# A decoder layer on one core: three moves in the order of its routing work

## The chip, the cores and the metric

The kernel runs on one core of one Trainium2 chip. The metric is the device time of one execution in microseconds (us); the runs' median is taken. Before the change it is 916.27 us (3 runs, 916.19 to 916.81). The engines are TensorE (PE in the profile), VectorE (DVE), ScalarE (ACT), GpSimd (POOL) and SyncE (SP); SP here does nothing but issue DMAs.

## What is computed

16 batches of 100 tokens, 128 wide, go through one post-norm decoder layer: a gated linear attention, a cross attention to 1444 context rows for each batch, and a mixture of 8 experts of which each token takes two.

```python
x = _layernorm(x + attn(x, ...))
x = _layernorm(x + xattn(x, ctx_1024, ctx_1024, ...))   # softmax over 1444 keys, 16 heads
# expert part
logits = flat_x @ Wr
top_vals, top_idx = jax.lax.top_k(logits, 2)
rw = softmax(top_vals)
h = silu(flat_x @ Wg[e]) * (flat_x @ Wu[e])              # 512 hidden, for the two experts e of a token
out = sum over the two of rw * (h @ Wd[e]) * 12 ** -0.5
x = _layernorm(x + out)
```

## The kernel before

**Phases.** The cross attention runs batch by batch, in 18 phases numbered from -2 to 15. Phase p takes the scores, the exponentials and the value products of batch p in 24 steps, prepares batch p+2 (context, keys), finds the row maxima of batch p+1 and finishes batch p-1. In a phase TensorE's order is written out: each step has its score matmuls (L1701), one or two "maximum units" (L1685, L1678: a product whose row maximum VectorE takes, L1387), sometimes a "fill" from a table, and on odd steps the value products (L1718). All fills use one PSUM bank, so a fill waits until the one before it has been read. There are two banks for maximum units, so TensorE can be at most two units ahead of VectorE's reductions. When all 39 units of a batch are reduced, VectorE turns the maxima into rows (mrow, L1394), and only then GpSimd's place_max (L700 to L708) makes the queries of the next batch.

**Routing of the first twelve batches.** It lies in phase 14. ROUTING says at which step TensorE does which fill: X0 to X2 transpose the normed tokens (L1517), L0 makes the logits (L1523, followed on VectorE by the comparison of the experts), P0 counts places (L1532, L1535, followed on VectorE by count_tiles, place_rows and list_rows, whose last instruction writes `slot`, L1362). ROWS_AT and EXP_AT place ScalarE's part; routing_weights on VectorE comes a step after EXP_AT. With the slots GpSimd scatters the tokens' rows to DRAM, one indirect DMA for each batch and choice (L802), 24 in all. GpSimd's order is fixed: wait for the slots, two scatters, place_max, ten scatters; in phase 15 the gate of batch 14 and twelve scatters.

**Expert tiles.** The sorted rows make 40 tiles of 128 rows: 26 (group 0, the first twelve batches) and 14 (group 1, the last four). In tile i, TensorE multiplies (up: 24 matmuls L1510 to L1512; down of tile i-2: 12 matmuls L1793 to L1795) and turns the rows of tile i+2 (L1763). VectorE copies the gate and up weights of tile i+1 (L1419) and forms hh (L1429); ScalarE makes silu, the rounded half hhi (L1045) and copies the result out (L1052); the low half hlo = hh - hhi is formed by GpSimd (L865) or by VectorE (L1435), as low_by_vector(i) says. SP's order in tile i is: load the rows of tile i+5 (L569), load the down weights of tile i+1 (L581), store the result of tile i-2 (L588). The load of tile 26, the first of group 1, waits until all 8 scatters of the last four batches have landed (rows_out[1]); in SP's order it comes in tile 21.

**Routing of the last four batches.** It lies in the first tiles. PE_AT, ACT_AT and DVE_AT give the tile of each piece: Y, G, O finish the last batch, N norms the four batches (VectorE, L1161, tile 6), X transposes them, L, R, S are logits and comparison, E the exponential, P, Q, U the places and slots, W and V the weights. From tile SCATTER_FROM on GpSimd issues their 8 scatters, two for each tile, and VectorE forms hlo in these four tiles.

**The end.** When the results of tiles 0 to 25 are stored, GpSimd gathers them with 24 indirect DMAs (L808). In the code it then forms hlo of the last tile, 39, waits for all stores and gathers group 1 with 8 more, with the inverse square root of group 0 (L872) after the fourth. VectorE adds each block of four batches (add_experts, L1443 to L1450) once its gathers have landed, then norms.

Of the kernel before, what the change touches and what calls it, by code (L numbers as in the profile page):

```python
# [31 lines left out]
P = 128  # L32
# [1 line left out]
EPS = 1e-5  # L34
STEPS = 24
MX_EARLY = 16
EXP_AT = 10
CLEAR_AT = 9
ROWS_AT = (2, 4, 6)
MX_FROM = 15  # L40
GATE_AT = ((-2, 17), (-2, 21), (-1, 2), (-1, 6))
MX_UNTIL = 15
# [8 lines left out]
         15: "G0", 18: "O0", 19: "V0", 22: "V1", 23: "V2"}  # L51


ROUTING = {1: "X0", 3: "X1", 5: "X2", 8: "L0", 13: "P0"}
STAGE_OF = {"T": "A", "K": "A", "V": "B", "Y": "D", "G": "D", "O": "D", "X": "R", "L": "R", "P": "R"}
AHEAD = {"A": 2, "B": 1, "C": 0, "D": -1, "R": 0}

# [6 lines left out]
def fill_at(u, has):  # L64

    if u in FILLS and STAGE_OF[FILLS[u][0]] in has:
        return FILLS[u]
    return ROUTING.get(u) if "R" in has else None

# [70 lines left out]
def decoder_layer(nc, t, out, comb_dram):  # L140
    B, N, D = t["x"].shape
    S = t["ctx_1024"].shape[1]
    H, DH = 16, 8
    E = t["L0_ffn_Wr"].shape[1]
# [35 lines left out]
    NT = len(TILES)  # L180
# [44 lines left out]
        for p in range(max(B - peeled, 2), B):  # L225
            phase((p // 2, p % 2), stages(p, B))

    PE_AT = {0: "Y", 2: "G", 3: "O", 7: "X", 9: "L", 13: "P"}
    ACT_AT = {2: "G", 7: "X", 8: "B", 11: "E"}
    DVE_AT = {0: "Y", 3: "O", 6: "N", 9: "L", 10: "R", 11: "S", 13: "P", 14: "Q", 15: "U", 21: "W", 22: "V"}  # L230
    POOL_AT = {0: "Y", 4: "N", 9: "B"}
    SCATTER_FROM = 16
    SCATTER_TO = SCATTER_FROM + SIZES[1]
    GATHER_FROM = SLOTS[0] + LAG + 1

    def low_by_vector(i):

        return SCATTER_FROM <= i < SCATTER_TO or GATHER_FROM <= i < NT - 1

    def low_count(by_vector, i):  # L240

# [23 lines left out]
    with ExitStack() as ctx:  # L265
        def sb(name, shape, dt=F32, stack=ctx):
            return stack.enter_context(nc.sbuf_tensor(name, shape, dt))
# [46 lines left out]
        X1 = sb("X1", [N, B, P])  # L314
        X2 = sb("X2", [N, B, P])
# [18 lines left out]
        R = sb("R", [P, 6, P + H], stack=first)  # L334
# [84 lines left out]
        G = sb("G", [N, B, 2, D], stack=late)  # L419
# [207 lines left out]
        def _(pool):  # L627
# [234 lines left out]
            def low_hidden(i):  # L862

                pool.wait_ge(hhi_done, i + 1)
                nc.gpsimd.tensor_tensor(hlo[i % HS][:, :], hh[i % HS][:, :], hhi[i % HS][:, :], ALU.subtract)\  # L865
                  .then_inc(hlo_done, 1)
# [7 lines left out]
            for i in range(SLOTS[0] + LAG + 1):  # L874
# [6 lines left out]
                if POOL_AT.get(i) == "B":  # L881
                    low_rows(EARLY)
                if i == SCATTER_FROM:
                    pool.wait_ge(rows_lo, TB)
                    pool.wait_ge(placed, 2)
                if SCATTER_FROM <= i < SCATTER_TO:
                    for c in range(2):
                        scatter(1, SPLIT + i - SCATTER_FROM, c)
            for j in range(HS):
                pool.wait_ge(eo_stored[j], 16 * len(range(j, SLOTS[0], HS)))  # L890
            for b in range(SPLIT):
                for c in range(2):
                    gather(0, b, c)
            low_hidden(NT - 1)
            for j in range(HS):
                pool.wait_ge(eo_stored[j], 16 * len(range(j, NT, HS)))
            for b in range(SPLIT, B):
# [8 lines left out]
        def _(act):  # L906
# [84 lines left out]
            def phase(batch, has):  # L991
                for u in range(STEPS):
# [7 lines left out]
                    if name and name[0] in "TKVGX":  # L1000
                        other = later(batch, AHEAD[STAGE_OF[name[0]]])
                        if not prepared(name, num(other)):
                            read_work(name, other)
                    if "R" in has and u in ROWS_AT:
                        high_rows(ROWS_AT.index(u))
                    if "R" in has and u == EXP_AT:
                        exponentials(0)
# [48 lines left out]
            for i in range(NT):  # L1056
# [4 lines left out]
                if i >= LAG:  # L1061
                    copy_out(i - LAG)
                if ACT_AT.get(i) == "G":
                    read_work("G0", last_batch)
                if ACT_AT.get(i) == "X":
                    src = final.filled(act, "x2T")
                    nc.scalar.activation(X2T[:, 0:TW], src[:, 0:TW], ACT.Copy).then_inc(final.reader("x2T"), 1)
                if ACT_AT.get(i) == "B":
                    high_rows(EARLY)
                if ACT_AT.get(i) == "E":  # L1070
                    exponentials(1)
# [5 lines left out]
        def _(dve):  # L1077
# [230 lines left out]
            def routing_shares(g):  # L1308

                blk, n = BLOCKS[g], SIZES[g]  # L1310
                for c in range(2):
                    nc.vector.scalar_tensor_tensor(picked[c][:, 0:n, :], rank[:, blk, :], float(c), ex[:, blk, :],
                                                   ALU.is_equal, ALU.mult)
                dve.drain()
                for c in range(2):
                    nc.vector.reduce_sum(WT[:, c, blk], picked[c][:, 0:n, :], AXL.X)
                dve.drain()
                for c in range(2):
                    nc.vector.tensor_tensor(WT[:, c, blk], WT[:, c, blk], rsm[:, 1, blk], ALU.mult)
# [45 lines left out]
            def phase(batch, has):  # L1365
                for u in range(STEPS):
# [30 lines left out]
                    if 0 <= k < KT // 2 and (not isinstance(batch[0], int) or 3 <= num(batch) + 3 < B):  # L1397
                        context_stats(later(batch, 3), (2 * k, 2 * k + 1))
                    if "R" in has and u == EXP_AT + 1:
                        routing_weights(0)  # L1400
# [31 lines left out]
            def low_hidden(i):  # L1432

                dve.wait_ge(hhi_done, i + 1)
                nc.vector.tensor_tensor(hlo[i % HS][:, :], hh[i % HS][:, :], hhi[i % HS][:, :], ALU.subtract)\  # L1435
                  .then_inc(hlo_made, 1)
# [30 lines left out]
            for i in range(NT):  # L1467
                if i + 1 < NT:
                    copy_weights(i + 1)
                if i and low_by_vector(i - 1):  # L1470
                    low_hidden(i - 1)
                hidden(i)
                if DVE_AT.get(i) in ("Y", "O"):
                    read_work(DVE_AT[i] + "0", last_batch)
                if DVE_AT.get(i) == "N":
                    block_norm(X2, EARLY, 2 + 2 * TB).then_inc(x2_done, 1)
                if DVE_AT.get(i) == "L":
                    copy_logits(1, final.filled(dve, "logits"), final.reader("logits"))
                if DVE_AT.get(i) == "R":
                    compare_experts(1)  # L1480
                if DVE_AT.get(i) == "S":
                    count_experts(1)
                if DVE_AT.get(i) == "P":
                    count_tiles(1, final.filled(dve, "place"))
                if DVE_AT.get(i) == "Q":
                    place_rows(1, final.filled(dve, "place"), final.reader("place"))
                if DVE_AT.get(i) == "U":
                    list_rows(1)
                if DVE_AT.get(i) == "W":
                    routing_weights(1)  # L1490
                if DVE_AT.get(i) == "V":
                    routing_shares(1)
            for k in range(EARLY):
                add_experts(k, range(BPB * k, BPB * k + BPB))
            last_variance(0)
# [11 lines left out]
        def _(pe):  # L1507
# [293 lines left out]
            for i in range(NT):  # L1801
                up(i)
                if PE_AT.get(i) in ("Y", "G", "O"):
                    fill_work(PE_AT[i] + "0", last_batch)
                if PE_AT.get(i) == "X":
                    pe.wait_ge(w_read, w_at("O0", B - 1) + 1)
                    pe.wait_ge(x2_done, TB)
                    transpose_x2(final.start(pe, "x2T"), EARLY).then_inc(final.filled_sem, 1)
                if PE_AT.get(i) == "L":
                    logits(final.start(pe, "logits"), BLOCKS[1]).then_inc(final.filled_sem, 1)  # L1810
                if PE_AT.get(i) == "P":
                    positions(final.start(pe, "place"), 1).then_inc(final.filled_sem, 1)
# [27 lines left out]
```

## Time and profile before

| | us |
|---|---|
| median of the runs before | 916.27 |
| the profiled execution, own time | 916.97 |
| its span, first to last instruction | 915.0 |
| outside the span | 1.97 |
| phase 14 (routing of the first twelve batches) | about 680 to 734 |
| phase 15 | about 734 to 754 |
| expert tiles on TensorE | 761.4 to 889.6 |
| gathers on GpSimd | 854.5 to 904.9 |
| last norm on VectorE ends | 911.85 |

Times in rows are counted from the start of the span. An entry such as [3.50 <-DVE X L1161] at a row's end says that the engine sat idle for 3.50 us before the instruction and which instruction released it. "issue" means that the profile shows nothing that it waited for.

### The profile page before, as it was taken

Reading aid. Unit: us, or ns where it says so; the run is one execution under the profiler, and the core shown is the slowest. Engines: PE = TensorE matmul, PEld = TensorE weight load, DVE = VectorE, ACT = ScalarE, POOL = GpSimd, SP = SyncE. Lnnn points to the kernel's source line nnn. Section 1 sums busy time; section 2 is a strip of 40 time slices with the busy share of each in tenths; the row PEclk is TensorE's granted clock in tenths of the full one; section 3 lists DMA queues with packets and bytes.
Section 4 is the critical chain, followed back from the end, with each engine's and each line's share of the span. In section 5 each row is a group of like instructions: output and inputs, shape, how many; then the busy total and the mean of one; then the engine's idle time right before and its main releaser. Section 6 shows DMA issues by size and latency. Waiting matters only on the chain.

```text
span 915.0 us, 22741 instructions
## 1 busy us (share of the span) xinstructions
PE 715.5 (78%) x8175; PEld 407.3 (45%) x8175; DVE 647.2 (71%) x1426; ACT 539.0 (59%) x904; POOL 547.2 (60%) x708
## 2 busy tenths in 40 slices
PE   5674658789988888898888888888976885778740
PEld 3563323344434444444444444443433435778740
DVE  5659865787787787877877877878686514676674
ACT  3230302388787787787787877877863584566520
POOL 5777831264667767768676656457635373545665
PEclk9766765699999999999999999999996697999975
DMA  5000055416242453552655432533422013334442
GB/s 148 33 0 2 0 114 89 82 34 106 87 73 79 72 123 95 82 113 66 120 104 165 77 82 57 91 67 52 82 81 37 13 35 102 122 126 152 151 127 54
DMA packets 59809, 75.42 MB, mean 82 GB/s; under 512 B 7907, under 2 KB 44099, under 8 KB 59715
## 3 DMA queue, kind: packets, MB, share of 16 engines
q1 hardware_dynamic: 56642, 70.82, 34.0%
q0 software_dynamic: 3072, 3.30, 1.4%
q8 instruction: 65, 1.06, 0.5%
q14 instruction: 30, 0.24, 0.1%
HBM read 43.24 MB, written 20.35 MB: 69 GB/s over the span
## 4 chain that ended last, share of the span: by engine, by line
PE 50%; DVE 19%; issue 11%; POOL 10%; DVEq 3%; POOLq 2%; ACT 2%; DMA 1%; SPq 1%; ACTq 0%
PE PS L1718 14%; PE PS L1685 12%; DVE mxs L1387 11%; PE PS L1510 4%; PE PS L1701 4%; POOL G L808 4%; PE PS L1511 3%; PE PS L1512 3%; POOL rows_dram L802 2%; PE PS L1548 2%; PE PS L1590 1%; PE PS L1607 1%; PE PS L1593 1%; DVEq L1390 1%; PE PS L1678 1%
## 5 line engine op out<-in xcount | busy, mean ns | idle before, releaser
L1387 DVE TENSOR_REDUCE mxs<-PS 128x1 f32<-128x481 f32 (+1 forms) x624 | 382.6, 651 | 128.7 <-PE PS L1685 119.1
L997 ACT ACTIVATE pr<-PS 128x800 f32<-128x800 f32 (+1 forms) x384 | 310.3, 837 | 114.6 <-PE PS L1701 112.6
L1685 PE MATMUL PS<-khi,qbd 64*128 64x481 f16 (+1 forms) x576 | 194.1, 390 | 72.1 <-DVE mxs L1387 68.2
L1718 PE MATMUL PS<-pr,vs 128*18 128x200 f32 x3072 | 171.1, 341 | 0.3 <-ACT pr L997 0.3
L1701 PE MATMUL PS<-qs,ks 57*128 57x200 f16 x1536 | 165.0, 253 | 2.4 <-ACT pr L997 2.3
L1685 PEld LDWEIGHTS PS<-khi,qbd 64*128 64x128 f16 x576 | 52.1, 94 | 175.5 <-DVE mxs L1387 135.7
L727 POOL TENSOR_TENSOR klo<-exact,khi 128x361 f16<-128x361 f32 x64 | 55.9, 875 | 93.7 <-ACT exact L926 93.7
L718 POOL TENSOR_TENSOR xlo<-exact,xhi 128x512 f16<-128x512 f32 (+1 forms) x48 | 52.7, 1100 | 90.5 <-ACT exact L918 90.5
L1718 PEld LDWEIGHTS PS<-pr,vs 128*18 128x18 f32 x3072 | 71.8, 98 | 58.0 <-issue 27.0
L1701 PEld LDWEIGHTS PS<-qs,ks 57*128 57x128 f16 x1536 | 68.2, 95 | 51.9 <-issue 31.2
L1510 PE MATMUL PS<-xT,wcur 128*128 128x128 f16 x320 | 57.4, 223 | 11.1 <-issue 9.8
L1511 PE MATMUL PS<-xT,wcur 128*128 128x128 f16 x320 | 57.3, 223 | 0.0
L1512 PE MATMUL PS<-xT,wcur 128*128 128x128 f16 x320 | 57.3, 223 | 0.0
L865 POOL TENSOR_TENSOR hlo<-hh,hhi 128x512 f16<-128x512 f32 x26 | 31.5, 1214 | 42.0 <-ACT hhi L1045 42.0
L1419 DVE COPY wcur<-W_all 128x2048 f16 x40 | 34.4, 860 | 25.9 <-issue 19.2
L1096 DVE BATCH_NORM_STATS2 cstat<-ct 128x6 f32<-128x128 f32 x192 | 44.5, 279 | 6.5 <-DMA ct<-in_ctx 6.5
L933 ACT ACTIVATE vs<-PS 128x512 f32<-128x512 f32 (+1 forms) x48 | 26.8, 558 | 34.3 <-PE PS L1512 34.3
L802 POOL DMA_INDIRECT rows_dram<-XB,slot x32 | 33.3, 1039 | 22.9 <-issue 21.8
L924 ACT ACTIVATE khi<-PS,kbias 128x361 f16<-128x361 f32 x64 | 36.1, 565 | 16.7 <-PE PS L1512 16.6
L1045 ACT ACTIVATE hhi<-hh 128x512 f16<-128x512 f32 x40 | 25.2, 630 | 35.2 <-DVE hh L1429 34.1
L675 POOL TENSOR_TENSOR xn<-ct,csm 128x1536 f32<-128x1536 f32 x16 | 44.1, 2754 | 2.5 <-issue 0.7
L671 POOL TENSOR_TENSOR ct<-ct,csm 128x1536 f32<-128x1536 f32 x16 | 44.0, 2753 | 2.3
(238 smaller groups left out, 1470.6 us busy)
## 6 DMA issues: line engine op xcount, KB each, us to landing
ks<-k_dram SPq DMA_DIRECT2D x192, 90.2 KB
ct<-in_ctx SPq DMA_DIRECT2D x16, 704.0 KB
wcur<-W_all SPq DMA_DIRECT2D x40, 256.0 KB
k_dram<-khi SPq DMA_DIRECT2D x16, 361.0 KB, 3.1
k_dram<-klo SPq DMA_DIRECT2D x16, 361.0 KB, 4.2
xt<-rows_dram SPq DMA_DIRECT2D x40, 64.0 KB, 2.0
eo_dram<-eo SPq DMA_DIRECT2D x40, 64.0 KB
wst<-in_L_ffn_Wg SPq DMA_DIRECT2D x8, 256.0 KB, 2.7
```

Source lines behind the costliest of these rows:

```text
L718: nc.gpsimd.tensor_tensor(xlo[s][:, cols], exact[:, cols], xhi[s][:, cols], ALU.subtract)\
L727: nc.gpsimd.tensor_tensor(klo[s][:, cols], exact[:, cols], khi[s][:, cols], ALU.subtract)\
L802: nc.gpsimd.indirect_dma_start(out=rows_dram[g][:, :], out_offset=bass.IndirectOffsetOnAxis(ap=slot[:, c, b:b + 1], axis=0), in_=rows, in_ ...
L997: nc.scalar.activation(pr[u % 4][0:w, :, :, :].rearrange("p g h q -> p g (h q)"), score[h][0:w], ACT.Exp, scale=SCALE).then_inc(exp_done, 1)
L1096: ins = nc.vector.bn_stats(cstat[s][0:w, k, :], ct[s][0:w, k, :])
L1387: nc.vector.reduce_max(mxs[s][:, tile, c:c + 1], mxp[unit_slot(s, unit)][:, 0:CHW[c]], AXL.X)\
L1510: nc.tensor.matmul(dst, hi, right_hi, start=start, stop=False, skip_group_check=not start)
L1511: nc.tensor.matmul(dst, hi, right_lo, start=False, stop=False, skip_group_check=not start)
L1512: return nc.tensor.matmul(dst, lo, right_hi, start=False, stop=True, skip_group_check=not start)
L1685: nc.tensor.matmul(dst, rows, khi[s][half, keys], start=True, stop=True).then_inc(mx_filled, 1)
L1701: last = nc.tensor.matmul(score[h][:, g, 2 * N * i:2 * N * i + 2 * N], ks[s][rows, r, P * kt:P * kt + P], qs[s][rows, r, :, :].rearrange(" ...
L1718: last = nc.tensor.matmul(pvp[32 * c:32 * c + 2 * VW, 2 * N * h:2 * N * (h + 1)], vs[s][:, place:place + 2, :].rearrange("p g i -> p (g i) ...
```

## The change

It edits tables and moves one step. The routing fills of the first twelve batches come 0 to 2 steps earlier in phase 14: X1 from step 3 to 2, X2 from 5 to 4, L0 from 8 to 7, P0 from 13 to 11, the exponential from 10 to 9. In the expert tiles every piece from X to V comes two tiles later, but ScalarE's rounding of the rows (B) stays at tile 8; the scatters move from tiles 16 to 19 to tiles 18 to 21, and with them the tiles whose hlo VectorE forms. The hlo of tile 39 moves from GpSimd, behind the 24 gathers, to VectorE, behind the last tile and ahead of add_experts.

```diff
-EXP_AT = 10
+EXP_AT = 9
-ROWS_AT = (2, 4, 6)
+ROWS_AT = (2, 3, 5)
-ROUTING = {1: "X0", 3: "X1", 5: "X2", 8: "L0", 13: "P0"}
+ROUTING = {1: "X0", 2: "X1", 4: "X2", 7: "L0", 11: "P0"}
-    PE_AT = {0: "Y", 2: "G", 3: "O", 7: "X", 9: "L", 13: "P"}
-    ACT_AT = {2: "G", 7: "X", 8: "B", 11: "E"}
-    DVE_AT = {0: "Y", 3: "O", 6: "N", 9: "L", 10: "R", 11: "S", 13: "P", 14: "Q", 15: "U", 21: "W", 22: "V"}
+    PE_AT = {0: "Y", 2: "G", 3: "O", 9: "X", 11: "L", 15: "P"}
+    ACT_AT = {2: "G", 8: "B", 9: "X", 13: "E"}
+    DVE_AT = {0: "Y", 3: "O", 6: "N", 11: "L", 12: "R", 13: "S", 15: "P", 16: "Q", 17: "U", 23: "W", 24: "V"}
-    SCATTER_FROM = 16
+    SCATTER_FROM = 18
     def low_by_vector(i):
-        return SCATTER_FROM <= i < SCATTER_TO or GATHER_FROM <= i < NT - 1
+        return SCATTER_FROM <= i < SCATTER_TO or GATHER_FROM <= i < NT
# GpSimd, after the 24 gathers of group 0
-            low_hidden(NT - 1)
# VectorE, after its last tile, ahead of add_experts
+            low_hidden(NT - 1)
```

TensorE in phase 14, from the last matmul of P0 (L1535) to the last maximum units (L1678); + stands in the new kernel only:

```order
 L1535 MATMUL PS<-SEL,ones 100x8
 L1718 MATMUL PS<-pr,vs 18x200 x8
+L1685 MATMUL PS<-khi,qbd 128x481
+L1701 MATMUL PS<-qs,ks 128x200 x4
+L1685 MATMUL PS<-khi,qbd 128x481
+L1701 MATMUL PS<-qs,ks 128x200 x4
+L1685 MATMUL PS<-khi,qbd 128x481
+L1718 MATMUL PS<-pr,vs 18x200 x8
 L1678 MATMUL PS<-khi,qrest 128x482
 L1701 MATMUL PS<-qs,ks 128x200 x4
```

Two steps with three maximum units and one set of value products now stand behind P0; before they stood ahead of it.

GpSimd in the expert tiles, from the rounding of the last four batches' rows (L793) to their scatters (L802); in brackets what an instruction waits for:

```order
 L793 TENSOR_TENSOR XB<-X,XB 100x4x128 [waits rows_hi]
-L865 TENSOR_TENSOR hlo<-hh,hhi 128x512 [waits hhi_done] x6
+L865 TENSOR_TENSOR hlo<-hh,hhi 128x512 [waits hhi_done] x8
 L802 DMA rows_dram<-XB,slot 1792x256 [waits placed,rows_lo]
 L802 DMA rows_dram<-XB,slot 1792x256 x7
```

The eight scatters stand two tiles later.

GpSimd at the end, the gathers of group 0 and the first ones of group 1 (L808):

```order
 L808 DMA G<-eo_dram,slot 100x128 [waits eo_stored2,eo_stored3,eo_stored1,eo_stored0]
 L808 DMA G<-eo_dram,slot 100x128 x23
-L865 TENSOR_TENSOR hlo<-hh,hhi 128x512 [waits hhi_done]
 L808 DMA G<-eo_dram,slot 100x128 [waits eo_stored2,eo_stored3,eo_stored1,eo_stored0]
 L808 DMA G<-eo_dram,slot 100x128 x3
```

The subtraction of tile 39 has left GpSimd's queue; the wait for the stores of group 1 follows the 24 gathers at once.

## Rows read from the trace of the kernel before

**Rows 1.** Timeline of GpSimd, phase 14: start of place_max (start, duration, what, [idle]).

```profile
723.50 0.22 POOL L700 TENSOR_TENSOR qless<-qrows,mrow 128x16 f16<-128x16 f16 x1 [0.23 <-DVE mrow L1394]
```

**Rows 2.** Timeline of TensorE, phase 14 and the first expert matmul.

```profile
696.85 2.29 PE L1523 MATMUL PS<-Wr,X2T 128*100 128x8 f32 x24
...
708.63 0.58 PE L1685 MATMUL PS<-khi,qbd 64*128 64x481 f16 x1 [8.21 <-DVE mxs L1387]
...
710.47 1.54 PE L1718 MATMUL PS<-pr,vs 128*18 128x200 f32 x16
...
720.50 1.15 PE L1678 MATMUL PS<-khi,qrest 128*128 128x481 f16 x2 [3.00 <-DVE mxs L1387]
...
761.42 0.40 PE L1763 MATMUL PS<-ident,xt 128*128 128x128 f16 x2 [7.46 <-DMA xt<-rows_dram]
```

**Rows 3.** Timeline of VectorE, phase 14: the reading of the fill ahead of the logits.

```profile
694.88 0.49 DVE L1239 TENSOR_TENSOR y<-PS,rden 100x32 f32<-100x32 f32 x4
```

**Rows 4.** Busy time by stretch: PE, PEld, DVE, ACT, POOL, granted clock, DMA share, GB/s.

```profile
709.00:724.00 15.00, 11.92 (x98) 5.16 (x97) 11.28 (x35) 5.12 (x8) 2.76 (x4) 0.50 0.03 7
```

**Rows 5.** Timeline of TensorE, tile 7: the transposes of the last four batches.

```profile
786.67 0.85 PE L1517 MATMUL PS<-ident,X 100*128 100x100 f32 x4 [3.50 <-DVE X L1161]
```

**Rows 6.** Timeline of VectorE: hh of tiles 7, 9, 25, 26.

```profile
787.05 0.68 DVE L1429 TENSOR_TENSOR hh<-sg,PS 128x512 f32<-128x512 f32 x1
...
794.11 0.68 DVE L1429 TENSOR_TENSOR hh<-sg,PS 128x512 f32<-128x512 f32 x1
...
840.57 0.69 DVE L1429 TENSOR_TENSOR hh<-sg,PS 128x512 f32<-128x512 f32 x1
...
842.61 0.69 DVE L1429 TENSOR_TENSOR hh<-sg,PS 128x512 f32<-128x512 f32 x1
```

**Rows 7.** Line L1419, VectorE's weight copies: ns minimum, median, maximum.

```profile
L1419 DVE COPY wcur<-W_all x40: 678/695/1687, 750.2 to 875.4; 128x2048 f16 x40
```

**Rows 8.** Timeline of GpSimd: last scatter, first gathers of both groups, tile 39.

```profile
827.32 1.02 POOL L802 DMA_INDIRECT rows_dram<-XB,slot  x1 [0.30 <-issue]
...
854.48 1.06 POOL L808 DMA_INDIRECT G<-eo_dram,slot  x1 [4.18 <-DMA eo_dram<-eo]
...
886.88 1.17 POOL L865 TENSOR_TENSOR hlo<-hh,hhi 128x512 f16<-128x512 f32 x1
892.31 1.01 POOL L808 DMA_INDIRECT G<-eo_dram,slot  x1 [4.26 <-DMA eo_dram<-eo]
```

**Rows 9.** Scatters and gathers, from issue to landing.

```profile
DMA to landing us min/median/max: 2.6/2.7/4.2
```

**Rows 10.** Timeline of SP: load of tile 26, store of tile 25, down weights of 35 and 39.

```profile
830.82 0.39 SPq L569 DMA_DIRECT2D xt<-rows_dram  x1
...
849.91 0.61 SPq L588 DMA_DIRECT2D eo_dram<-eo  x1
...
869.97 0.64 SPq L581 DMA_DIRECT2D wcur<-W_all  x1
...
879.57 0.64 SPq L581 DMA_DIRECT2D wcur<-W_all  x1
```

**Rows 11.** The longest wait of SP between 819 and 850: total, times, longest (us).

```profile
SPq L588 <- ACT eo L1052: 1.9, 1, 1.9
```

**Rows 12.** Timeline of TensorE: down of tile 35 and of tile 39.

```profile
873.55 0.23 PE L1793 MATMUL PS<-wcur,hhi 128*128 128x128 f16 x1 [0.55 <-DMA wcur<-W_all]
...
888.15 0.27 PE L1793 MATMUL PS<-wcur,hhi 128*128 128x128 f16 x1 [6.98 <-POOL hlo L865]
```

**Rows 13.** Timeline of VectorE: hlo of tile 38, the adding of the first blocks.

```profile
878.02 0.69 DVE L1435 TENSOR_TENSOR hlo<-hh,hhi 128x512 f16<-128x512 f32 x1 [0.70 <-ACT hhi L1045]
...
879.28 2.35 DVE L1443 SCALAR_TENSOR_TENSOR X<-G,WT,X 100x128 f32<-100x128 f32 x8
...
888.54 2.35 DVE L1443 SCALAR_TENSOR_TENSOR X<-G,WT,X 100x128 f32<-100x128 f32 x8 [1.68 <-DMA G<-eo_dram,slot]
...
892.38 0.17 DVE L1455 TENSOR_SCALAR RSTD<-MV 100x12 f32<-100x12 f32 x1
```

## Prediction

> **What bounds the kernel now.** I read the chain that ended last first. From phase 14 on it has four legs, and each was then read in the timelines of its engines.
>
> Leg 1: the maxima of phase 14 and the scatters. GpSimd does two scatters, then place_max, then the other 22. place_max starts only 0.23 us after the second scatter, and what releases it is the turned maxima, not the slots [rows 1]. So two arms meet there. The 22 scatters then run without a break to 758.2, and TensorE has idled 7.46 us when the first rows arrive at 761.42 [rows 2]. Whatever moves place_max moves the start of the expert tiles.
>
> Leg 2: the tiles up to 25, whose last store releases the first gather. SP loads tile 26 at 830.82 and stores tile 25 at 849.91 [rows 10], and between 819 and 850 its longest wait is 1.9 us, at the beginning [rows 11]. So SP's own queue sets the pace there, 19.09 us from that load to that store, and the first gather follows at 854.48 [rows 8].
>
> Leg 3: 24 gathers on GpSimd, from 854.48 to 886.86, (886.88 - 854.48) / 24 = 1.35 us each [rows 8].
>
> Leg 4: hlo of tile 39 on GpSimd, TensorE's last products at 888.15 after 6.98 us of idling [rows 12], copy, store, and only then the next gather, at 892.31 [rows 8]. That is a hole of 5.45 us in the gathers. The other eight gathers and the last norms follow.
>
> **Part one: routing sooner in phase 14.** The slots get ready some 2 us sooner. That is worth nothing by itself: the two scatters end sooner, but place_max still waits for the maxima, and the 22 scatters stand behind place_max. What counts is when the last maximum is turned, and TensorE and VectorE decide that together.
>
> The logits may start when VectorE has read the fill ahead of them, at 694.88 + 0.49 = 695.37 [rows 3], not at 696.85 [rows 2]: 1.48 us sooner. VectorE's comparison follows, and TensorE's wait of 8.21 us [rows 2] ends 1.48 us sooner, at 707.15. But one step pair less now stands ahead of the logits: one unit, one score and unit pair and one set of value products come behind them. There TensorE is granted 0.50, its 1.2 GHz level [rows 4]. A set of value products takes 1.54 us, and one unit and two pairs took 710.47 - 708.63 = 1.84 us [rows 2], so two thirds of that with one set is 2.7 us. The last unit comes 2.7 - 1.5 = 1.2 us later. The wait behind P0, 3.00 us [rows 2], stays: VectorE's counting is as long as before, and two units is all that TensorE has in advance. I take 0.1 off, since TensorE has a little more to do in that wait. Sum: **+1.1 us**.
>
> Bounds: the change puts about 4.4 us of TensorE's work behind P0's wait (one unit 0.5 and the 1.84 and 1.54 of rows 2, then half a microsecond for the last unit). At the full level that would be 2.1 less: -1.0. If the logits gain only 1.1, it is +1.5.
>
> **Part two: the last batches' chain two tiles later.** It removes a wait: TensorE stood 3.50 us for the norm before it could transpose, in tile 7 [rows 5]. But VectorE is inside that norm itself, and its hh of tile 7, 787.05 [rows 6], stays where it is. Ahead of L there are now four tiles from there without routing, where there were two (787.05 to 794.11, with the wait). A tile without routing takes 842.61 - 840.57 = 2.04 us [rows 6]. So hh of tile 11 comes at 787.05 + 4 x 2.04 + 0.85 for the transposes [rows 5] + 0.35 until TensorE is back in step = 796.4. L, R, S, E, P, Q and U then take what they took. The slots, and all eight scatters, come 796.4 - 794.11 = 2.3 us later.
>
> Who waits for that: SP, with all that is behind it in its queue. The last scatter was issued at 827.32 [rows 8] and landed 2.7 us later [rows 9], at 830.0; SP came to the load of tile 26 at 830.82 [rows 10]. So 0.8 us were spare, and SP stood for nothing. Now SP gets there earlier (the chain's slow tiles lie two places further back), and the rows later: it will stand for about 5 us, with the down weights of tile 22 and the store of tile 19 behind it. Measured on the clock, the load of tile 26 comes 2.3 - 0.8 = 1.5 us later, and the same queue work follows it up to the store of tile 25 (19.09 us). Sum: **+1.5 us**, carried into the first gather.
>
> Bounds: with only 0.5 for transposes and restart hh of tile 11 is at 795.7, so +0.8. A weight copy takes 0.695 us at the median but up to 1.687 [rows 7]. If that happens in all four tiles, each takes 1.0 more: 787.05 + 4 x 3.04 = 799.2, so 5.1 - 0.8 = +4.3. If the last scatter lands after 4.2 us [rows 9] as well, +5.8. W and V at tiles 23 and 24 I cost at nothing: SP's queue hides them, as it is late there already.
>
> The Trainium skill's page "SBUF — State Buffer" (section "Who interferes with whom") says that a VectorE copy in its two-port mode and a GpSimd instruction shut each other out for a whole instruction, and that issue order decides which of them waits. By that rule a tile costs 2.04 or 3.04 according to who starts first, in all four tiles ahead of L; the spread in rows 7 fits it, though that row doesn't show which GpSimd instruction stood beside which copy.
>
> **Part three: hlo of tile 39 on VectorE.** The instruction takes 0.69 us there, and for tile 38 VectorE waited 0.70 for ScalarE before it [rows 13]. add_experts then starts at 879.28 + 1.39 = 880.7 in place of 879.28. A block takes 892.38 - 888.54 = 3.84 us [rows 13], so two blocks end at 888.4, and the third could not start before its gather landed, 888.54. The cover is thin, 0.2 us; beyond it each tenth goes to the variance and so to GpSimd's power.
>
> TensorE's last products then wait for the down weights. Those of tile 35 were issued at 869.97 [rows 10] and taken at 873.55 after a wait for that DMA [rows 12], 3.58 us; those of tile 39 are issued at 879.57 [rows 10], so 883.15. From the last products to the next gather it took 892.31 - 888.15 = 4.16 us, so the store lands for a gather at 887.3, when GpSimd has just ended its 24th at 886.86 and needs its 0.3 between two. The next gather comes at 887.3, 5.0 us sooner. Four gathers of 1.35 end at 892.7, and the variance is ready at 892.38 + 0.17, so the power fits in. I take **-4.8 us**, 0.2 off for the four semaphore waits. Bounds: -5.1 (the gap is 0.3) to -2.8: if the store takes as long to a gather as that of tile 25, 854.48 - 849.91 = 4.57, it comes at 883.15 + 1.75 (products to 889.6 in the table, 1.45, and 0.3 for the copy) + 4.57 = 889.5.
>
> **Sum.** +1.1 + 1.5 - 4.8 = -2.2 us. Against the profiled execution's own 916.97 (its span of 915.0 and 1.97 around it, which stay) this is 914.8; that execution lies 0.7 above the median of the runs, so in the runs' terms 916.27 - 2.2 = **914.1**. What a measurement of this kernel can tell from no change is about 0.2%, 1.8 us, so the forecast lies just outside it.
>
> **Rivals.**
> Slow tiles, no visible change. Each of the four tiles ahead of L costs 3.04; B = +4.3, sum +0.6: 916.9. For it: copies of up to 1.687 occur. Against: 840.57 to 842.61 is such a tile without one.
> A late last store, no visible change. Part three gives 2.8 only, sum -0.2: 916.1. For it: the 24th gather ends with less than 0.5 us to spare. Against: nothing but gathers is left on the DMA queues by then.
> Slower: SP stands at the load of tile 26 for scatters that land late. Slow inserted tiles and a landing of 4.2 give +5.8 there; sum +2.1: 918.4. It decides once that load comes more than 5.5 us later than 830.82, after 836.3. For it: that wait had 0.8 us to spare and its cause moves two tiles back. Against: the eight scatters' landing is 2.7 at the median.
> Faster still: TensorE at its full level behind P0, and tiles at 2.04 throughout. -1.0 + 0.8 - 4.8 = -5.0: 911.3. Against: TensorE stands idle for 8.21 us shortly before.
> That the change doesn't do what it says is part of the forecast already: sooner slots bring no sooner scatter but two.
>
> **Chances.** Forecast 38%, faster still 13%: faster by over 0.2% 51%. Slow tiles 26%, late store 12%: within 0.2% 38%. SP's wait 11%: slower. The range leaves out the slower case and the end of the faster one: 911.6 to 917.2. The forecast alone reaches from 912.4 to 914.4.
>
> **What would show it.** In the new profile: place_max released by mrow after an idle time of about 3 us on GpSimd, some 1 us later than 723.50; TensorE's first expert matmul near 762.5; no wait of TensorE for the norm in tile 7, and in its place a wait of SP for the scatters of about 5 us before the load of tile 26, which comes near 833.4 (1.1 + 1.5 later); first gather near 857; 24th and 25th gather less than 1 us apart; hlo of tile 39 on VectorE ahead of add_experts. Wrong it is if place_max starts before 723, if SP doesn't stand for those scatters, or if the gap between the two groups of gathers stays above 2 us.

## The result and the profile after

| | kernel before | kernel after |
|---|---|---|
| median of 18 runs each, us | 916.14 | 913.88 |
| lowest to highest, us | 912.81 to 917.84 | 910.95 to 915.99 |
| ratio, with its interval | 1 | 0.9976 [0.9966, 0.9986] |
| span of the profiled execution, us | 915.0 | 909.0 |

The forecast was -2.2 us (914.1); measured is -2.26 us (913.88). The two profiled spans differ by 6.0, over two and a half times as much as the medians: the profiled execution of the kernel after is its shortest one (910.95). So a term can't be read off one pair of traces. Below, times are counted from a mark that the change does not touch: VectorE's copy of `pvs` at the head of phase 14 (683.07 in the profile before, 681.24 in the one after). On ScalarE and VectorE line numbers are smaller by one than before.

Phase 14 on GpSimd, after (timeline: start, duration, what, [idle]); it answers to [rows 1]:

```profile
715.01 1.25 POOL L802 DMA_INDIRECT rows_dram<-XB,slot  x1 [10.16 <-issue]
716.56 1.00 POOL L802 DMA_INDIRECT rows_dram<-XB,slot  x1 [0.30 <-issue]
721.30 0.22 POOL L700 TENSOR_TENSOR qless<-qrows,mrow 128x16 f16<-128x16 f16 x1 [3.74 <-PE PS L1701]
...
737.03 0.46 POOL L734 TENSOR_TENSOR y<-y,vrow 100x128 f32<-100x128 f32 x1
```

The slots come sooner, and GpSimd then idles 3.74 us for the maxima, where about 3 was forecast. But place_max stands at 721.30, before 723, the point from which the prediction called itself wrong. And the gate (L734) is not waited for any more. Before, GpSimd waited 0.84 us for it, between the tenth and the eleventh of the 22 scatters:

```profile
740.10 0.45 POOL L734 TENSOR_TENSOR y<-y,vrow 100x128 f32<-100x128 f32 x1 [0.84 <-DVE y L1239]
```

TensorE in phase 14 and at the first expert matmul, after; it answers to [rows 2]:

```profile
692.01 2.29 PE L1523 MATMUL PS<-Wr,X2T 128*100 128x8 f32 x24 [0.45 <-DVE y L1238]
...
703.69 0.58 PE L1685 MATMUL PS<-khi,qbd 64*128 64x481 f16 x1 [8.11 <-DVE mxs L1386]
...
714.80 0.58 PE L1685 MATMUL PS<-khi,qbd 64*128 64x481 f16 x1 [3.12 <-DVE mxs L1386]
715.87 1.54 PE L1718 MATMUL PS<-pr,vs 128*18 128x200 f32 x16
...
758.46 0.40 PE L1763 MATMUL PS<-ident,xt 128*128 128x128 f16 x2 [8.23 <-DMA xt<-rows_dram]
```

The waits behind L0 and P0 stay (8.11 and 3.12, before 8.21 and 3.00), and the first set of value products behind P0's wait takes 1.54 us, the same as the set in [rows 2] that ran at half level. From the logits to place_max it is 29.29 us, before 26.65: 2.64 more, where the prediction has 1.1 + 1.48 = 2.58. What differs is the way to the logits: 10.77 us from the mark, before 13.78, so 3.0 us sooner and not 1.48.

The last batches' chain: VectorE's hh of tiles 7 to 11 (timeline), one weight copy, and GpSimd beside it:

```profile
784.07 0.67 DVE L1428 TENSOR_TENSOR hh<-sg,PS 128x512 f32<-128x512 f32 x1
...
786.78 0.69 DVE L1428 TENSOR_TENSOR hh<-sg,PS 128x512 f32<-128x512 f32 x1 [1.44 <-ACT sg L1037]
...
789.84 0.67 DVE L1428 TENSOR_TENSOR hh<-sg,PS 128x512 f32<-128x512 f32 x1
791.40 1.57 DVE L1418 COPY wcur<-W_all 128x2048 f16 x1 [0.88 <-PE PS L1795]
792.89 0.67 DVE L1428 TENSOR_TENSOR hh<-sg,PS 128x512 f32<-128x512 f32 x1
...
794.91 0.69 DVE L1428 TENSOR_TENSOR hh<-sg,PS 128x512 f32<-128x512 f32 x1 [0.38 <-ACT sg L1037]
```

```profile
791.25 1.16 POOL L865 TENSOR_TENSOR hlo<-hh,hhi 128x512 f16<-128x512 f32 x1 [1.89 <-ACT hhi L1044]
```

The four tiles take 2.71, 3.06, 3.05 and 2.02 us, together 10.84, where the prediction has 9.36 (4 x 2.04 + 0.85 + 0.35).

TensorE's wait of 3.50 us for the norm [rows 5] is gone, but most of its idle time there is not. Two other pauses stand in the new trace, and the profile names nothing that they wait for:

```profile
781.68 0.22 PE L1793 MATMUL PS<-wcur,hhi 128*128 128x128 f16 x1 [1.36 <-issue]
...
784.25 0.22 PE L1510 MATMUL PS<-xT,wcur 128*128 128x128 f16 x1 [1.74 <-issue]
```

In 17 us around the place TensorE is busy 12.46 us before (783 to 800) and 13.59 after (780 to 797), so only 1.1 us of idle time has gone.

SP at the load of tile 26 and the store of tile 25 (its longest wait from 815 to 850, then its timeline):

```profile
SPq L569 <- DMA rows_dram<-XB,slot: 3.5, 1, 3.5
```

```profile
826.24 0.33 SPq L588 DMA_DIRECT2D eo_dram<-eo  x1
830.18 0.32 SPq L569 DMA_DIRECT2D xt<-rows_dram  x1
...
848.83 1.22 SPq L588 DMA_DIRECT2D eo_dram<-eo  x1
```

SP stands for the scatters. From that load to that store it is 18.65 us, before 19.09 [rows 10].

GpSimd at the end, after; it answers to [rows 8]:

```profile
852.42 1.05 POOL L808 DMA_INDIRECT G<-eo_dram,slot  x1 [4.46 <-DMA eo_dram<-eo]
...
883.92 1.11 POOL L808 DMA_INDIRECT G<-eo_dram,slot  x1 [0.30 <-issue]
885.33 1.00 POOL L808 DMA_INDIRECT G<-eo_dram,slot  x1 [0.30 <-issue]
...
889.24 1.00 POOL L808 DMA_INDIRECT G<-eo_dram,slot  x1 [0.30 <-issue]
890.78 2.34 POOL L872 TENSOR_TENSOR RSTD<-RSTD,minushalf 100x12 f32<-100x12 f32 x1 [0.54 <-DVE RSTD L1454]
```

and VectorE there:

```profile
878.13 0.69 DVE L1434 TENSOR_TENSOR hlo<-hh,hhi 128x512 f16<-128x512 f32 x1 [0.70 <-ACT hhi L1044]
878.74 2.37 DVE L1442 SCALAR_TENSOR_TENSOR X<-G,WT,X 100x128 f32<-100x128 f32 x8
...
886.69 2.35 DVE L1442 SCALAR_TENSOR_TENSOR X<-G,WT,X 100x128 f32<-100x128 f32 x8 [0.36 <-DMA G<-eo_dram,slot]
...
890.52 0.17 DVE L1454 TENSOR_SCALAR RSTD<-MV 100x12 f32<-100x12 f32 x1
```

The hole between the 24th and the 25th gather is gone (0.30 idle). The third block still waits 0.36 us for its gather, so the hlo of tile 39 ahead of it costs nothing. New is a wait of 0.54 for the variance.

### The profile page after: what moved, and what is told of

It reads as the page before. It is cut to its first block, busy times and chain, and to the rows that moved or that the text cites. A ratio compares the mean times of both kernels' runs of the same rounds, so it can differ in the third digit from the quotient of the medians.

```text
span 909.0 us, 22741 instructions
## 1 busy us (share of the span) xinstructions
PE 718.3 (79%) x8175; PEld 409.9 (45%) x8175; DVE 646.5 (71%) x1427; ACT 539.9 (59%) x904; POOL 544.5 (60%) x707
## 4 chain that ended last, share of the span: by engine, by line
PE 48%; DVE 20%; issue 11%; POOL 10%; DVEq 4%; POOLq 2%; SPq 2%; DMA 2%; ACT 1%; ACTq 0%
PE PS L1718 14%; PE PS L1685 12%; DVE mxs L1386 11%; PE PS L1510 4%; PE PS L1701 4%; POOL rows_dram L802 3%; POOL G L808 3%; PE PS L1512 3%; PE PS L1511 3%; PE PS L1548 2%; PE PS L1607 1%; DVEq L1389 1%; PE PS L1678 1%; DVE X L1160 1%; PE PS L1590 1%
## 5 line engine op out<-in xcount | busy, mean ns | idle before, releaser
L1510 PE MATMUL PS<-xT,wcur 128*128 128x128 f16 x320 | 59.0, 226 | 10.9 <-issue 9.9
L1512 PE MATMUL PS<-xT,wcur 128*128 128x128 f16 x320 | 59.1, 226 | 0.0
L1511 PE MATMUL PS<-xT,wcur 128*128 128x128 f16 x320 | 59.1, 226 | 0.0
L865 POOL TENSOR_TENSOR hlo<-hh,hhi 128x512 f16<-128x512 f32 x25 | 29.5, 1182 | 43.7 <-ACT hhi L1044 43.7
L802 POOL DMA_INDIRECT rows_dram<-XB,slot x32 | 33.0, 1030 | 20.3 <-issue 19.2
```

What stands on the lines that cost most here:

```text
L802: nc.gpsimd.indirect_dma_start(out=rows_dram[g][:, :], out_offset=bass.IndirectOffsetOnAxis(ap=slot[:, c, b:b + 1], axis=0), in_=rows, in_ ...
L1510: nc.tensor.matmul(dst, hi, right_hi, start=start, stop=False, skip_group_check=not start)
L1511: nc.tensor.matmul(dst, hi, right_lo, start=False, stop=False, skip_group_check=not start)
L1512: return nc.tensor.matmul(dst, lo, right_hi, start=False, stop=True, skip_group_check=not start)
```

## The experiments

Each kernel was run beside the kernel before on the same chip, and the ratio is to that one; its medians there were 914.68 us for the four of the first group, 914.51 for the next four and 914.58 for the last four, which ran on another chip than the first eight. A difference in us below is worked out from the ratio, which is not exactly that of the two medians, so the two can differ by up to 1.1 us (918.16 - 914.68 is 3.5, where the ratio 1.0028 gives 2.6).

### Each part alone, and one and three together

The diffs are the parts of the diff above: the first three tables; the tables of the tiles with SCATTER_FROM; the move of low_hidden(NT - 1) with low_by_vector.

> Part one alone: the kernel before with the routing of the first twelve batches sooner in phase 14. The forecast's own term: +1.1 us, so 917.2 beside 916.1. Rival (the half-level stretch of TensorE ahead of the logits gets shorter by the change itself): -1.1 us, 915.0. In the profile, from VectorE's copy of pvs at the head of phase 14 to the logits: 13.8 us before, 10.8 after; the rival expects 10.8 here. A second rival, that this shorter stretch came by chance in the one profiled execution of the kernel after, expects 13.8 - 1.5 = 12.3. From the logits to place_max all three expect about 29.3 (26.65 before, 29.29 after).

Measured: 914.88 us, ratio 1.0000 [0.9987, 1.0013]. In its trace the logits come 12.32 us after the mark and place_max 41.53 (kernel before: 13.78 and 40.43). That is the second rival's number: the 3.0 us of the first trace were not the change's. place_max stands 1.1 later, just as forecast. But from place_max to the first expert matmul it is 37.40 us, before 37.92: the first matmul is only 0.58 later (78.93 and 78.35).

> Part two alone: the kernel before with the last batches' chain and scatters two tiles later. Forecast's term: +1.5 us, 917.6. Rival from the trace of the kernel after (the first gather 0.9 us later against the start of the expert tiles): +0.9, 917.0. A rival that the two tiles bring nothing at all, since SP makes the lost time good behind its wait: 0, 916.1. In the profile: SP waits 3 to 5 us for the scatters ahead of the load of tile 26, which comes about 1.5 to 2.3 us later against the first expert matmul (69.40 us in the kernel before), and TensorE's wait for the norm in tile 7 (3.50) is gone. Phase 14 as in the kernel before: 13.8 us from the copy of pvs to the logits; if 10.8 shows here, that stretch changes by chance.

Measured: 918.16 us, 1.0028 [1.0011, 1.0045], so +2.6 us. The wait of SP, and its load:

```profile
SPq L569 <- DMA rows_dram<-XB,slot: 5.6, 1, 5.6
```

```profile
828.20 0.61 SPq L588 DMA_DIRECT2D eo_dram<-eo  x1
834.51 0.32 SPq L569 DMA_DIRECT2D xt<-rows_dram  x1
```

TensorE's wait for the norm in tile 7 is gone, and SP stands 5.6 us in its place. The load comes 72.75 us after the first expert matmul, 3.35 later than before. Part two is a loss by itself, by the point a larger one than the 1.5 forecast (the interval reaches from 1.0 to 4.1). Phase 14 is as in the kernel before (13.64 us to the logits).

> Part three alone: the kernel before with hlo of tile 39 on VectorE. Forecast's term: -4.8 us, 911.3. By the trace of the kernel after: -4.4 (first to 25th gather 4.92 shorter, 0.52 given back as GpSimd's power waits for the variance), 911.7. A rival in which the medians' small difference of 2.3 us is this part's, because the last gathers and norms wait for something else: -2.3, 913.8. In the profile: 24th to 25th gather less than 1.7 us from start to start, hlo of tile 39 on VectorE, phase 14 with 13.8 us from the copy of pvs to the logits.

Measured: 911.65 us, 0.9966 [0.9953, 0.9979], so -3.1 us. In the trace the hole is gone (1.31 us from the 24th gather's start to the 25th's, before 6.45), and the power waits 0.78 us. From the first gather to the end of the last norm it is 52.68 us, before 57.37.

> Parts one and three, the last batches' chain left where it was. By the forecast's terms: +1.1 - 4.8 = -3.7, so 912.4, 1.5 below the kernel after (913.9). By the terms read in the trace of the kernel after: -1.1 - 4.4 = -5.5, 910.6. If the chain two tiles later is worth something after all (a gain that only shows with sooner gathers), this is no faster than the kernel after, 913.9 or more. In the profile: SP stands less than 1 us for the scatters ahead of the load of tile 26, TensorE stands about 3.5 us for the norm in tile 7; 10.8 us from the copy of pvs to the logits if that comes by the change, 12.3 if not.

Measured: 911.16 us, 0.9961 [0.9939, 0.9982], so -3.6 us. The point is below the kernel after (0.9976), but the two intervals overlap. Around the load of tile 26 SP waits 1.0 us at most, and not for scatters; 12.33 us to the logits, again the value of part one alone.

### What SP's wait is worth

```diff
# SP: in place of  if XS <= i + XS - 1 < NT: load_rows(i + XS - 1)
+                first = i + XS - 1
+                for j in ((first,) if first < SLOTS[0] else ((first - 2,) if first - 2 >= SLOTS[0] else ())):
+                    if XS <= j < NT:
+                        load_rows(j)
```

> The kernel after, but SP issues the loads of the rows of group 1 (tiles 26 to 39) two tiles later in its order, so that the down weights and stores that stood behind the wait for the last batches' scatters go ahead of it. Theory: part two costs 2.6 us because the load of tile 26 holds SP's queue (3.5 us of standing in the kernel after, 5.6 with part two alone); then this takes back about 2.6: ratio to the kernel before 0.9948 against 0.9976 of the kernel after; SP waits under 1 us for rows, and the first gather comes about 92.0 us after the first expert matmul instead of 94.0. Rival: the whole chain of tiles is late, not only SP's queue, and the tiles' own pace on TensorE and VectorE ends the leg: gain under 1 us, ratio 0.997 or above, first gather still near 94.

Measured: 910.55 us, 0.9952 [0.9933, 0.9971]: 2.2 us less than the kernel after by the points, where 2.6 was expected (the two intervals just overlap). In its trace SP's wait for the scatters is 0.9 us, and the first gather comes 90.23 us after the first expert matmul, where it was 93.96. The rival (tiles late, not SP) is out as far as that leg goes in this trace. But in that execution, one of the longer ones (912.40), most of it is lost again at the end:

```profile
879.68 1.00 POOL L810 DMA_INDIRECT G<-eo_dram,slot  x1 [0.30 <-issue]
884.93 1.08 POOL L810 DMA_INDIRECT G<-eo_dram,slot  x1 [4.24 <-DMA eo_dram<-eo]
```

The 24 gathers are done sooner than tile 39 is stored, and the hole is back, 4.24 us, with a DMA as its end: the store of tile 39, not the subtraction. That store is issued 124.65 us after the first expert matmul, in the kernel after 124.33: the end of the tiles did not come sooner with the first gather.

### What the slots are worth that come sooner

```diff
# GpSimd, phase 14, ahead of place_max; then behind it; then in phase 15
-                    scatter(0, 0, 0)
-                    scatter(0, 0, 1)
+                    for b in range(2):
+                        for c in range(2):
+                            scatter(0, b, c)
-                    for b in range(1, SPLIT // 2):
+                    for b in range(2, SPLIT // 2 + 1):
-                    for b in range(SPLIT // 2, SPLIT):
+                    for b in range(SPLIT // 2 + 1, SPLIT):
```

> The kernel after, but with four scatters ahead of place_max in GpSimd's order (in the 3.6 us in which it idles there), ten behind it and ten behind the gate, in place of 2, 10 and 12. Theory: the slots that come 5 us sooner are worth nothing only because the order of GpSimd leaves place_max ahead of the other scatters; then the last scatter and the first expert matmul come 2 x 1.29 = 2.6 us sooner, 75.7 to 76.3 us after the copy of pvs at the head of phase 14 where parts one and three alone gave 78.9; ratio about 0.9948. place_max stays where it is (41.5 us after that copy). Rival: the two more scatters delay place_max (they take 2.6 of 3.6 us idle) or the loads meet a later resource, and nothing is won: ratio 0.9976.

Measured: 910.71 us, 0.9955 [0.9940, 0.9970], 1.9 less than the kernel after by the points. Four scatters fit in front, and place_max is not delayed by them:

```profile
719.06 0.98 POOL L802 DMA_INDIRECT rows_dram<-XB,slot  x1 [0.30 <-issue]
721.10 0.22 POOL L700 TENSOR_TENSOR qless<-qrows,mrow 128x16 f16<-128x16 f16 x1 [1.06 <-DVE mrow L1394]
```

From place_max to the first expert matmul it is 34.79 us, in part one alone 37.40: 2.6 less, as expected. SP stands 5.6 us for the last batches' scatters here, in the two executions of the kernel after 3.5 and 6.0; whether a part of the 2.6 goes back to it is not shown.

> Parts one and three with the chain of the last batches where it was in the kernel before, and four scatters ahead of place_max (4, 10, 10). If the four scatters are worth 2.6 and part two's undoing 1.4 to 2.6: 0.9961 (parts one and three alone) less 0.0028, 0.9933. If the expert tiles wait for the norm of the last batches in tile 7 and cannot use an earlier start: 0.9961.

Measured: 907.65 us, 0.9921 [0.9902, 0.9940], so -7.2 us; expected was 0.9933. The expert tiles use the earlier start. The power in GpSimd's queue becomes the next wait:

```profile
885.44 1.00 POOL L808 DMA_INDIRECT G<-eo_dram,slot  x1 [0.30 <-issue]
888.72 2.34 POOL L873 TENSOR_TENSOR RSTD<-RSTD,minushalf 100x12 f32<-100x12 f32 x1 [2.28 <-DVE RSTD L1455]
```

> The kernel after with both edits: four scatters ahead of place_max, and SP's loads of group 1 two tiles later. If both are worth 2.6 us and add: ratio 0.992. If part two is no better than its undoing even when SP does not stand, this equals the version with parts one and three and four scatters ahead (0.9933); if it is better, TensorE's 3.5 us wait for the norm in tile 7 was worth something once SP is free.

Measured: 908.93 us, 0.9927 [0.9904, 0.9949]. With SP freed, part two gives what its undoing gives (0.9921), so the medians show no worth of TensorE's 3.50 us wait for the norm in tile 7 [rows 5], which part two removes. They do not show that it is worth nothing: in this trace the first gather comes 90.31 us after the first expert matmul, in the version before it 92.58, and then GpSimd stands 1.76 us for the store of tile 39 and 1.38 for the variance. These are one execution each, and SP's edit was not run with the old chain, so this stays open.

### The end, and three second executions

```diff
# GpSimd: behind the 32 gathers            # VectorE: adding ahead of the norms
-                if b == SPLIT + 1:
-                    last_power(0)
+            last_power(0)
             last_power(1)
...
-            for k in range(EARLY):
-                last_norm(0, range(BPB * k, BPB * k + BPB))
             for b in range(SPLIT + 2, B):
                 add_experts(EARLY + b - SPLIT, range(b, b + 1))
             last_variance(1)
+            for k in range(EARLY):
+                last_norm(0, range(BPB * k, BPB * k + BPB))
```

> Parts one and three, four scatters ahead of place_max (4, 10, 10), and GpSimd's inverse square root of the first twelve batches behind all 32 gathers, with VectorE adding the last two batches ahead of the norms of the first twelve. In the version without this last edit that root waited 2.28 us for the variance with four gathers behind it. Theory: VectorE's adding of the three blocks now sets when the variance is there, and the four gathers need not wait for it; from first gather to the end of the last norm 54.99 us becomes 52 to 53.5, ratio 0.989 to 0.991. Rival: the norms of the first twelve batches (3.2 us) now stand at the very end on VectorE and give it all back: 0.992, or slower.

Measured: 905.97 us, 0.9907 [0.9881, 0.9934], so -8.5 us, the fastest kernel here; the interval overlaps that of the version without the last edit. The eight gathers run without a break, and the root waits for nothing:

```profile
891.58 1.01 POOL L808 DMA_INDIRECT G<-eo_dram,slot  x1 [0.30 <-issue]
892.62 2.31 POOL L873 TENSOR_TENSOR RSTD<-RSTD,minushalf 100x12 f32<-100x12 f32 x1
896.02 1.03 POOL L873 TENSOR_TENSOR RSTD<-RSTD,minushalf 100x4 f32<-100x4 f32 x1 [1.09 <-DVE RSTD L1454]
```

From the first gather to the end of the last norm it is 50.95 us in place of 54.99, and to the last instruction 54.88 in place of 58.16. Of these 3.3 us the points show 1.3 (0.9907 and 0.9921, on two chips).

> Part three alone, looked at again, since its traces say -4.6 us and its medians -3.1. If the gain is the same in every execution, 24th to 25th gather is 1.3 to 1.4 us from start to start again. If it depends on how soon the first gather comes against the last store, an execution whose first gather is sooner than 91.9 us after the first expert matmul shows a larger gap, and one that is later does not.

One execution, 908.30 us. The gap is 1.42 us from start to start, the first gather 91.77 us after the first expert matmul, and from it to the end of the last norm 53.65. By the second theory 91.77, just under 91.9, should have come with a larger gap; it did not. No smaller gain showed, so the question it was run for stays open.

> The kernel after, looked at again. If the time from the copy of pvs to the logits differs from one execution to the next only because TensorE is granted its full level sooner or later, it is one of the values seen so far with part one: 9.6, 10.8 or 12.3 us, and place_max lies 38.8, 40.1 or 41.5 us behind the copy with it. If it hangs on the kernel's code, it is 10.8 again. SP waits 3 to 6 us for the scatters at the load of tile 26.

One execution, 913.97 us, close to the median. 12.29 us to the logits, and place_max 41.59 after the mark; SP waits 6.0 us.

```profile
724.25 0.22 POOL L700 TENSOR_TENSOR qless<-qrows,mrow 128x16 f16<-128x16 f16 x1 [3.74 <-DVE mrow L1393]
```

So the same kernel that showed 10.77 and 40.06 shows 12.29 and 41.59.

> The kernel before, looked at again. Three executions with the old order of phase 14 showed 13.6 to 13.9 us from the copy of pvs to the logits, and place_max 40.4 to 40.5 behind that copy. If the full level of TensorE comes sooner by chance here too, the logits come after 12 us or less; place_max then comes sooner as well, and part one's own effect is the difference between like cases, +1.1. If it is 13.8 again, the new order makes room for the sooner return.

One execution, 910.51 us. The logits come 11.38 us after the mark and place_max 38.03, 2.4 sooner than in the three others with the old order. So the sooner return of the level comes with either order.

## Why the level, and not the change, moved place_max in the first trace

In the profile after, TensorE's last long wait ahead of the logits ends at 682.42:

```profile
682.42 0.58 PE L1685 MATMUL PS<-khi,qbd 64*128 64x481 f16 x1 [2.47 <-DVE mxs L1386]
```

Busy time in three-microsecond stretches from 3 to 12 us behind the mark (PE, PEld, DVE, ACT, POOL, granted clock, DMA share, GB/s): the profile after, then the second execution of the same kernel.

```profile
684.24:687.24 3.00, 3.00 (x29) 1.21 (x27) 0.68 (x2) 2.27 (x4) 0.00 (x0) 0.50 0.50 75
687.24:690.24 3.00, 3.00 (x34) 1.54 (x31) 1.88 (x3) 2.60 (x4) 0.00 (x0) 0.70 0.53 83
690.24:693.24 3.00, 2.55 (x28) 1.85 (x25) 1.99 (x8) 1.72 (x3) 1.07 (x3) 1.00 0.54 84
```

```profile
685.66:688.66 3.00, 3.00 (x28) 1.21 (x27) 0.66 (x1) 2.27 (x4) 0.00 (x0) 0.50 0.49 69
688.66:691.66 3.00, 3.00 (x28) 1.41 (x25) 1.88 (x3) 2.62 (x4) 0.00 (x0) 0.50 0.52 80
691.66:694.66 3.00, 3.00 (x23) 1.36 (x15) 1.18 (x6) 1.00 (x3) 0.00 (x0) 0.50 0.56 87
```

Behind a wait of 2.47 us for VectorE, TensorE is granted 0.50, its 1.2 GHz level (1.00 is 2.4 GHz), and works without a pause. In the first execution the full level is back in the second of these stretches, in the other it is not back in the third. The kernel before shows the same two faces; in its second execution the stretch from 6 to 9 us behind the mark is at 1.00 already:

```profile
685.77:688.77 3.00, 2.71 (x33) 1.58 (x35) 2.02 (x4) 2.75 (x5) 0.00 (x0) 1.00 0.52 71
```

All fourteen traces, by when the level came back (us from the mark):

| | to the logits | to place_max |
|---|---|---|
| old order, back late (before, parts two and three alone) | 13.6 to 13.9 | 40.4 to 40.5 |
| old order, back sooner (second executions of before and part three) | 11.4 | 38.0 |
| new order, back late (5 traces) | 12.3 | 41.5 to 41.6 |
| new order, back sooner (3 traces, the profile after among them) | 10.8 | 40.1 |
| new order, soonest (1 trace) | 9.6 | 38.8 |

Like compared with like (back late), the new order costs place_max 1.1 us. The time of the level's return moves it by 2.4 us in the old order and by 1.5 or 2.7 in the new one. What decides that time no run here shows.

## Where the prediction was right, and where it missed

**Part one, +1.1.** The term for place_max measured +1.1 in like executions, and its two halves are there too: logits 1.46 sooner (1.48 forecast), logits to place_max 2.6 longer (2.58). The step that failed is the sentence "Whatever moves place_max moves the start of the expert tiles". Between the two stands the gate, which the reading of 22 scatters "without a break" had left out, and for which GpSimd waited 0.84 us before; the later place_max used that wait up. At the first expert matmul +0.55 is left (78.4 to 78.9 and 79.0). The runs show 0.0 [-1.2, +1.2], which alone would not tell 0.55 from 1.1. In the working of the term, two thirds of 1.84 and one 1.54 are 2.77, not 2.7, which by itself makes it +1.2. The test "wrong if place_max before 723" came out against the forecast (721.30), and the reason is not in the change: that line compared one execution with one. The "faster still" rival put the full level behind P0, and the first set of value products there still took 1.54; the level came back ahead of the logits instead, which no rival had.

**Part two, +1.5.** The mechanism is as forecast: the wait in tile 7 goes, SP's takes its place (3.5, 5.6 and 6.0 us; about 5 forecast), and SP's own queue carries it on to the first gather. The size was too small. From the first expert matmul to the load of tile 26 it is 69.05 us on average in six traces with the old chain and 72.45 in three with the new one, +3.4; to the first gather 91.92 and 94.30, +2.4. From that load to the store of tile 25, 18.0 to 18.65 us stand against 18.4 to 20.2, so about 1 us is made good there, where the forecast left the 19.09 as they were. The runs of part two alone say +2.6 [1.0, 4.1]. The step that was mis-sized is "a tile without routing takes 2.04 us": the four tiles took 10.84 us and, in part two alone, 10.51, against 9.36. That is 1.2 to 1.5 of the 1.9 by which the load of tile 26 was missed; the rest lies behind hh of tile 11 and was not traced. The rival "slow tiles" had the price per slow tile right (3.04; measured 3.06 and 3.05 in the one trace, 3.00 and 3.06 in the other), and two of the four were slow in each. The cause that it names, a slow weight copy, is there in only one of the two in each.

Why a weight copy is slow stands in the rows: in the third of the four tiles, the copy of 1.57 us (791.40 to 792.97) began 0.15 us into GpSimd's subtraction (791.25 to 792.41) and ended 0.56 after it. All eleven weight copies over 0.9 us in this trace began inside one of GpSimd's subtractions or its rounding (L865, L793) and ended about 0.55 after it. Of the other 29, 17 began inside a GpSimd instruction too, 14 of these inside the issue of a scatter or gather, and stayed under 0.9. By the rule of the Trainium skill that the prediction cites ("SBUF — State Buffer", section "Who interferes with whom"), the copy that comes second is shut out until the other is done, and the trace agrees: 0.56 after its end is nearly the whole of an undisturbed copy's 0.695. Why a tile is slow is shown less well: the second of the four took 3.06 us with a copy of only 0.79, and the fourth took 2.02 with one of 1.01.

**Part three, -4.8.** The hole closed as worked out, and VectorE had the room. From the first gather to the end of the last norm it is 57.76 us on average in four traces without the move and 53.29 in five with it: -4.5. The 0.3 that is missing is the step "the power fits in": the four gathers ended 5.2 us after the 24th (890.24 - 885.03), where the forecast had 5.8 (892.7 - 886.86), so GpSimd was through before the variance and waited 0.53 to 0.78 for it. The medians of part three alone say less, -3.1 [-4.3, -1.9]. The SP experiment shows a way in which an execution can get less (tile 39 stored after the 24 gathers are through), but the second execution of part three did not catch one; why the medians give less than the traces stays open.

**The sum.** By these traces +0.55 + 2.4 - 4.5 = -1.55 us, by the runs of the whole change -2.26 [-3.1, -1.3]; forecast was -2.2. The runs of the three parts alone add up to 0.0 + 2.6 - 3.1 = -0.5, each within 1.2 to 1.6, too wide to tell which sum is right. That the total is this close is owed in part to misses that cancel: part one was put 0.55 too high, part two 0.9 too low, part three's gain 0.3 too large. The second execution, of 913.97, stands near the forecast's marks: place_max at 724.25 (1 us after 723.50 forecast), the load of tile 26 at 834.59 (833.4), the first gather at 855.56 (857). The slower rival (the load after 836.3) did not occur in any trace.

## What to carry to other kernels

A step made sooner pays only as far as the next fixed order behind it lets it: the first scatter came 2.3 us sooner from the mark in like executions (the level back late in both), which was worth nothing that the runs show until two more scatters were put in front of place_max; that was then worth 2 to 4 us by the points, with intervals that overlap. (Four scatters in front in the old order, where GpSimd idled 0.23 us there, were not run.) A wait on a busy engine may be nearly free, while its replacement on a queue that is itself the limit is not: taking away TensorE's 3.5 us in tile 7 brought nothing that the medians show, and SP's 3.5 to 6 us cost about 2.5. Before a term is read off two traces, count from a mark that the change leaves alone, and take several executions.

## What the runs showed that was not expected

Fully busy at 0.50, TensorE had its full level back in the second of the three stretches shown above in one execution, and not by the end of the third in another of the same kernel; place_max moved by 2.4 us with it in the kernel before (40.43 and 38.03 from the mark) and by 1.5 in the kernel after (41.59 and 40.06). And the version with both orders on GpSimd changed and the last batches' chain left alone, at 0.9907 [0.9881, 0.9934], by the points takes about 6 us more off the kernel before than the change did.
